# A gather ring of 16, 8, 13, 16 and 16 slots in place of 8

## What was changed

The ring has its own number of slots in each pass. It now lies behind the one-hot buffers and ahead of the region that the passes use for other things, and where it has more than 8 slots it goes on into that region. The other buffers are moved within the region so that the part that the ring takes is free in that pass. In pass 2, GpSimd waits ahead of group 8 for the last stores of pass 1, whose buffers lie under the later slots. SyncE counts landings for each slot from the numbers of all passes that share a semaphore.

```diff
-SLOTS = 8
+SLOTS = (16, 8, 13, 16, 16)
...
-RING, OHOT, BIGB = SLOTS * CH * TW * 2, OHB * GE * 2, 17416 * 4
+OHOT, RING, BIGB = OHB * GE * 2, 8 * CH * TW * 2, 17416 * 4
...
-        ringb = flat[:, 0:RING].bitcast(bf16)
-        ring = ringb.rearrange("p (s k c) -> p s k c", s=SLOTS, k=CH)
+        ring = flat[:, OHOT:OHOT + 16 * CH * TW * 2].bitcast(bf16).rearrange("p (s k c) -> p s k c", s=16, k=CH)
...
-        mx, xe = part(5 * SB, SB), part(6 * SB, SB)
+        mx, xe = part(0, SB), part(SB, SB)
...
+        def landings(p, g):
+
+            of = SLOTS[p]
+            return 16 * CH * (sum(G // SLOTS[b] for b in range(p // 3 * 3, p) if g % of < SLOTS[b]) + g // of + 1)
...
-                    slot, st = g % SLOTS, g // SG % 2
+                    slot, st = g % SLOTS[p], g // SG % 2
                     if g % SG == 0:
                         pool.wait_ge(staged[st], 16 * (p * (G // SG // 2) + g // SG // 2 + 1))
-                    if g >= SLOTS:
-                        pool.wait_ge(s["slots_free"], g - SLOTS + 1)
+                    if p == 2 and g == SLOTS[1]:
+
+                        for h in range(2):
+                            pool.wait_ge(b_st[h], 32 * (STEPS // 2))
+                    if g >= SLOTS[p]:
+                        pool.wait_ge(s["slots_free"], g - SLOTS[p] + 1)
...
-                    sp.wait_ge(landed[p // 3][g % SLOTS], CH * 16 * (G // SLOTS * (p % 3) + g // SLOTS + 1))
+                    sp.wait_ge(landed[p // 3][g % SLOTS[p]], landings(p, g))
...
-                    at_row = [g % SLOTS * (CH * TW * 2) + k * (TW * 2) for k in range(CH)]
-                    at_one = [v % OHB * (GE * 2) + (RING + k * P * 2) for k in range(CH)]
+                    at_row = [g % SLOTS[p] * (CH * TW * 2) + (OHOT + k * (TW * 2)) for k in range(CH)]
+                    at_one = [v % OHB * (GE * 2) + k * P * 2 for k in range(CH)]
```

More of the change, by code:

```diff
@@ L47 @@
 FLAT = 16512
-RING, OHOT, BIGB = SLOTS * CH * TW * 2, OHB * GE * 2, 17416 * 4
+OHOT, RING, BIGB = OHB * GE * 2, 8 * CH * TW * 2, 17416 * 4
 WLAST = (P - 1) * 2
-assert G % (2 * SG) == 0 and T % UT == 0 and 0 < LEAD and NS * SB * NBAT >= G2 * GE
+assert all(G % n == 0 for n in SLOTS) and G % (2 * SG) == 0 and T % UT == 0 and 0 < LEAD and NS * SB * NBAT >= G2 * GE
 assert E <= KC * P and G * GE <= KC * P and N < PAD and KC == 1 << LK and KC * P == 1 << NK
@@ L82, in gnn_kernel @@
         flat = sb("flat", [P, RING + OHOT + BIGB], u8)
-        ringb = flat[:, 0:RING].bitcast(bf16)
-        ring = ringb.rearrange("p (s k c) -> p s k c", s=SLOTS, k=CH)
-        ring3 = flat[:, 0:SLOTS * CH * F * 4].bitcast(fp32).rearrange("p (s k c) -> p s k c", s=SLOTS, k=CH)
-        ohs = flat[:, RING:RING + OHOT]
+        ring = flat[:, OHOT:OHOT + 16 * CH * TW * 2].bitcast(bf16).rearrange("p (s k c) -> p s k c", s=16, k=CH)
+        ring3 = flat[:, OHOT:OHOT + 16 * CH * F * 4].bitcast(fp32).rearrange("p (s k c) -> p s k c", s=16, k=CH)
+        ohs = flat[:, 0:OHOT]
         ohb = ohs.bitcast(bf16).rearrange("p (s k e) -> p s k e", s=OHB, k=CH)
@@ L135, in gnn_kernel, with past_ring @@
         tw = sb("tw", [P, B7, TW], bf16)
-        ea = [part(h * SB, SB) for h in range(2)]
-        pm = [part((2 + h) * SB, SB) for h in range(2)]
-        gate = [part(4 * SB + h * (SB // 2), SB // 2).bitcast(bf16) for h in range(2)]
-        mx, xe = part(5 * SB, SB), part(6 * SB, SB)
-        exo = [part((7 + 2 * h) * SB, 2 * SB).rearrange("p (h m c) -> p h m c", h=2, m=2 * BL) for h in range(2)]
-        assert 11 * SB <= 17416
[L145 to L154, removed]
+        ea = [part((6 + h) * SB, SB) for h in range(2)]
+        pm = [part((8 + h) * SB, SB) for h in range(2)]
+        gate = [part(10 * SB + h * (SB // 2), SB // 2).bitcast(bf16) for h in range(2)]
+        mx, xe = part(0, SB), part(SB, SB)
+        exo = [part((2 + 2 * h) * SB, 2 * SB).rearrange("p (h m c) -> p h m c", h=2, m=2 * BL) for h in range(2)]
+        assert 11 * SB <= 17416
+        def past_ring(p, row):
+            return max(0, -(-(SLOTS[p] * CH * row - RING) // 4))
+        assert past_ring(0, TW * 2) <= 6 * SB and SLOTS[1] * CH * TW * 2 <= RING
+        K0 = 17416 - 4 * KC - 3 * G * CH
+        keys = [part(K0, KC), part(K0 + KC, KC)]
+        src_k, dst_k = part(K0 + 2 * KC, KC).bitcast(i32), part(K0 + 3 * KC, KC).bitcast(i32)
+        src_f, dst_f = part(K0 + 2 * KC, KC), part(K0 + 3 * KC, KC)
+        L0 = K0 + 4 * KC
+        scol = part(L0, G * CH)
+        dst_t = part(L0 + G * CH, G * CH)
+        sidx = part(L0 + 2 * G * CH, G * CH).bitcast(i32)
+        assert past_ring(2, TW * 2) <= K0 and past_ring(4, TW * 2) <= L0
+        X0 = L0 - XR * CH * F3
+        exr = part(X0, XR * CH * F3).rearrange("p (s k c) -> p s k c", s=XR, k=CH)
+        assert past_ring(3, F * 4) <= X0
         h0 = part(0, T * F).rearrange("p (t c) -> p t c", c=F)
@@ L176, in gnn_kernel @@
         s_carry = sem("s_carry")
-        landed = [[sem(f"landed{a}_{i}") for i in range(SLOTS)] for a in range(2)]
+        landed = [[sem(f"landed{a}_{i}") for i in range(max(SLOTS))] for a in range(2)]
+        def landings(p, g):
+            of = SLOTS[p]
+            return 16 * CH * (sum(G // SLOTS[b] for b in range(p // 3 * 3, p) if g % of < SLOTS[b]) + g // of + 1)
         staged = [sem(f"staged{i}") for i in range(2)]
@@ L673, in product @@
                                 exr[:, ds(g % XR, 1), :, 0:F].rearrange("p o k c -> p (o k) c"),
-                                ring3[:, ds(g % SLOTS, 1), :, :].rearrange("p o k c -> p (o k) c"),
+                                ring3[:, ds(g % SLOTS[3], 1), :, :].rearrange("p o k c -> p (o k) c"),
                                 ALU.mult).then_inc(s3["slots_free"], 1)
@@ L922, in _, with summing @@
             pe.wait_ge(s_last, 1)
-            def summing(s, a, width):
+            def summing(p, a, width):
+                s = q[p]
                 def visit(g, v, first):
-                    at_row = [g % SLOTS * (CH * TW * 2) + k * (TW * 2) for k in range(CH)]
-                    at_one = [v % OHB * (GE * 2) + (RING + k * P * 2) for k in range(CH)]
+                    at_row = [g % SLOTS[p] * (CH * TW * 2) + (OHOT + k * (TW * 2)) for k in range(CH)]
+                    at_one = [v % OHB * (GE * 2) + k * P * 2 for k in range(CH)]
                     pe.compute_val(at_row[0] + FLAT)
@@ L978, in _ @@
                         features(n % 2).then_inc(f_mm, 1)
-                    ga = tile_sums(0, i, a, ga, 0, summing(q[0], a, D3))
+                    ga = tile_sums(0, i, a, ga, 0, summing(0, a, D3))
             credit(q[1], OHB)
@@ L989, in _ @@
                     hb, a7 = a // B7, a % B7
-                    ga = tile_sums(1, i, a, ga, 0, summing(s1, a, F3))
+                    ga = tile_sums(1, i, a, ga, 0, summing(1, a, F3))
                     if a7 - 1 in AT:
@@ L1046, in _ @@
                     hb = a // B7
-                    ga = tile_sums(2, i, a, ga, 0, summing(s2, a, F3))
+                    ga = tile_sums(2, i, a, ga, 0, summing(2, a, F3))
                     if a % B7 == B7 - 1:
@@ L1114, in _ @@
                     hb = a // B7
-                    ga = tile_sums(4, i, a, ga, 1, summing(s4, a, D3))
+                    ga = tile_sums(4, i, a, ga, 1, summing(4, a, D3))
                     if a % B7 == B7 - 1:
```

## The program it belongs to

```python
h = jnp.maximum(_layernorm(x, axis=-1), 0.0)
x = x + _L0_gnn_ref(h, L0_gnn_W, src, dst)      # segment_sum((h * W)[src], dst)
h = jnp.maximum(_layernorm(x, axis=-1), 0.0)
x = x + _L1_gnn_ref(h, edge_index, ...)         # two SAGE convolutions: two gathers and mean sums
h = jnp.maximum(_layernorm(x, axis=-1), 0.0)
x = x + _L2_gnn_ref(h, edge_attr_64, src, dst, ...)
    # eh = edge_h @ W_fcr.T; alpha = segment softmax of eh
    # agg = segment_sum(alpha * (z[src] + eh), dst)
h = jnp.maximum(_layernorm(x, axis=-1), 0.0)
x = x + _L3_gnn_ref(h, edge_index, ...)         # sums by source, of rows gathered by destination
```

## The kernel as it stood

| | |
|---|---|
| time, median of 3 runs (lowest to highest) | 13,080.92 us (13,052.07 to 13,097.42) |
| the profiled execution: its own time | 13,078.07 us |
| its span | 13,076.0 us |
| GpSimd busy | 7,988.9 us (61%) |
| VectorE busy | 3,860.0 us (30%) |
| TensorE matmuls busy | 3,818.7 us (29%) |
| gathers, line 283 | 8,320, mean 960 ns |
| gather queue, share of the 16 DMA engines | 14.6% |

### One profiled run, no edit

How to read it: one execution, slowest core, us unless ns; L and a number is a source line. 1 busy time by engine, 2 the same in 40 slices (tenths; PEclk the granted TensorE clock), 3 DMA queues, 4 the chain that set the end, 5 groups by cost and what they waited for, 6 DMA issues and landing times.

```text
span 13076.0 us, 84496 instructions
## 1 busy us (share of the span) xinstructions
PE 3818.7 (29%) x18630; PEld 2926.2 (22%) x18631; DVE 3860.0 (30%) x4123; ACT 565.7 (4%) x810; POOL 7988.9 (61%) x8343
## 2 busy tenths in 40 slices
PE   1232222233333333311121123444444431212122
PEld 0111111122222222211111113333343321111111
DVE  3232333333333333244334421222222221111111
ACT  0000000011111111100000000000000000000000
POOL 4666666655555555566666765555555556666666
PEclk7555655656666666655555556676666665555555
DMA  3333333333334333312332312222222221111111
GB/s 89 88 100 95 90 98 90 95 108 118 118 112 128 119 113 117 99 35 41 55 62 53 55 36 52 64 61 63 62 63 60 63 51 37 36 36 37 36 36 35
DMA packets 712000, 950.45 MB, mean 73 GB/s; under 512 B 289345, under 2 KB 504385, under 8 KB 709453
## 3 DMA queue, kind: packets, MB, share of 16 engines
q0 software_dynamic: 266240, 385.62, 14.6%
q10 hardware_dynamic: 208528, 441.95, 11.2%
q1 hardware_dynamic: 236931, 119.79, 3.2%
HBM read 739.75 MB, written 206.15 MB: 72 GB/s over the span
## 4 chain that ended last, share of the span: by engine, by line
another core or an unknown queue 50%; issue 21%; DVE 9%; PE 8%; DMA 3%; DVEq 3%; ACTq 2%; ACT 2%; SPq 1%; POOL 0%
PE pair L937 3%; DMA flat<-gate_d 3%; DVE flat L418 2%; DVE flat L581 1%; DVE flat L582 1%; PE wide L951 1%; ACT flat L831 1%; DVEq L418 1%; PE pair L1094 1%; PE flip L1003 1%; DVEq L215 1%; PE flip L1004 1%; DVEq L221 1%; ACTq L777 1%
## 5 line engine op out<-in xcount | busy, mean ns | idle before, releaser
L283 POOL DMA_INDIRECT flat<-table,stage x8320 | 7984.2, 960 | 5065.1 <-issue 2445.3
L937 PE MATMUL pair<-flat 128*128 x9760 | 1446.9, 318 | 4501.9 <-issue 2404.2
L937 PEld LDWEIGHTS pair<-flat 128*128 x9760 | 1119.4, 125 | 4902.9 <-issue 4844.5
L418 DVE TENSOR_TENSOR flat<-fixed,dcol 128x1024 f32 x915 | 1078.6, 1219 | 1850.1 <-remote 1116.4
L1094 PE MATMUL pair<-flat 128*128 x4880 | 1132.3, 399 | 1599.6 <-DVE flat L689 1354.6
L1094 PEld LDWEIGHTS pair<-flat 128*128 128x128 f32 x4880 | 1038.9, 240 | 1687.4 <-issue 1683.7
L460 DVE TENSOR_REDUCE batch<-pair 128x65 f32<-128x195 f32 (+1 forms) x392 | 139.4, 356 | 2695.0 <-remote 2096.7
L1003 PE MATMUL flip<-ident,flat 128*128 128x128 f32 x840 | 352.7, 422 | 1425.3 <-ACT flat L831 863.7
L951 PE MATMUL wide<-flat,wbd 128*128 128x512 f32 x840 | 556.5, 808 | 510.2 <-issue 254.9
L689 DVE TENSOR_TENSOR flat<-fixed,dcol 128x512 f32<-128x512 f32 x610 | 404.7, 687 | 843.2 <-remote 572.4
L418 DVE TENSOR_TENSOR flat<-fixed,flat 128x1024 f32 x305 | 361.2, 1220 | 808.3 <-remote 585.9
(11 more groups left out here) (143 smaller groups left out, 1949.8 us busy)
## 6 DMA issues: line engine op xcount, KB each, us to landing
flat<-table,stage POOLq DMA_INDIRECT x8320
flat<-in_ea ACTq DMA_DIRECT2D x140, 768.0 KB
ex_d<-flat ACTq DMA_DIRECT2D x140, 768.0 KB
flat<-ex_d SPq DMA_DIRECT2D x208, 512.0 KB
flat<-gate_d ACTq DMA_DIRECT2D x280, 192.0 KB
pm_d<-flat ACTq DMA_DIRECT2D x70, 768.0 KB
flat<-pm_d ACTq DMA_DIRECT2D x70, 768.0 KB
sort_d<-flat ACTq DMA_DIRECT2D x14, 1024.0 KB
```

The costliest lines, as they stand in the source:

```text
L283: pool.indirect_dma_start(out=to_row, out_offset=None, in_=tables[p], in_offset=bass.IndirectOffsetOnAxis(ap=stage[:, st, c:c + 1].bitcast ...
L418: V.tensor_tensor(ohb[:, ds(v % OHB, 1), :, :].rearrange("p o k e -> p (o k) e"), base, col[:, ds(g * CH, CH)].unsqueeze(2).to_broadcast([ ...
L937: mm = M(bank[a % 2][:, 0:width], flat[:, ds(at_one[k], P * 2)].bitcast(bf16), flat[:, ds(at_row[k], TW * 2)].bitcast(bf16)[:, 0:width], s ...
```

## A guess before measuring

The prediction took the gather ring to bound all five passes, with about 1568 us of slot stops where it grows. Taking off 0.56 of these, 13,081 - 880 gave about 12,200 us, range 11,800 to 12,650 us.

## On the chip

The edit cost 3.4% of the run time.

| | before | after |
|---|---|---|
| time, median of 8 runs each | 13,088.62 us | 13,540.72 us |
| ratio, 95% interval | | 1.0345, 1.0327 to 1.0362 |
| span of the profiled execution | 13,076.0 us | 13,502.1 us |
| GpSimd busy | 7,988.9 us | 8,009.1 us |

What follows compares the result with a forecast made beforehand.

Steps and rivals of the forecast that it cites:

- the forecast's sum: Whole kernel: 13,081 us less 880 us of stops taken off the path, about 12,200 us.
- GpSimd stops 2,327 us for slots: All five passes: GpSimd's stops with no slot free sum to 2327 us in 344 waits, 6.8 us each.
- pass 1's 759 us of them would stay: Pass 1 keeps 8 slots and its own 759 us of stops, leaving about 1568 us where the ring grows.
- the ring sets the pace of the passes: All five passes: the gather ring sets the pace; a group's 8 gathers take 10 us, and GpSimd stops without a slot.
- landings are reported late and in bursts: Seen in pass 4: data has moved yet no slot is free, so landings seem reported late, then several groups used at once.
- a ring of 16 halves the stops: Where the ring grows: about twice as many groups issued between stops, stops no longer than before, halving 1568 us.
- the whole 880 us: Gain forecast where the ring grows: 0.56 of the 1568 us of stops taken off the path.
- the lists limit the lead to 9 to 16 groups: Point against the gain: index lists, double-buffered by 8 groups and loaded only on a landing, limit the lead.
- pass 3 advances with the consumer: Point against the gain: in pass 3 the index lists and the ex loads advance with the consumer; no separate size given.
- The forecast's way to the slow side: Landings held back until issue stops, stops growing with the ring, list loads adding 300 us: 13,380 us; chance of slower 0.04.

## Review

### Why the prediction was wrong

The change made the kernel 3.45% slower (13,088.62 to 13,540.72 us), where 12,200 us was forecast, between 11,800 and 12,650.

**The main cause** is pass 3, which went from 2,705 to 3,031 us. With 16 slots GpSimd no longer stopped there for a slot, but for the next list of indices. There are two list buffers, a list covers eight groups, and SyncE asks for it only when it has passed on the last group of an earlier one; in pass 3 it does that at the pace of the consumers, VectorE and TensorE. So 91 stops of 7 us for slots (636 us) became 24 stops of 39 us for lists (946 us), of which 853 us went by before the list was asked for. With 8 slots in pass 3 and all else as in the change the kernel took 13,151 us, 389 us less, and pass 3 2,700 us. With 16 slots and four list buffers it took 13,178 us, and pass 3 2,689 us, with 85 stops for slots again.

**Why fewer and longer stops cost more** is read from counts and not tested by itself. The consumers of pass 3 go on for a few microseconds when GpSimd resumes, and then nearly stand. Count each stop with the 5 us behind it (the 5 us are chosen from the timeline): the kernel before had 89 x 5 + 615 = 1,060 us of such time, the kernel after 24 x 5 + 938 = 1,058, the one with only pass 3 put back to 8 slots 89 x 5 + 612 = 1,057, and the one with four lists 85 x 5 + 604 = 1,029 us. The sum hardly changes; 65 stops less lose 325 us that ran beside the issue, and the pass grew by 327. (A stop here is a pause of over 1 us between gathers, less the usual 0.3.) Only the changed kernel differs much in the number of stops, so the 5 us rests on that one comparison: with 6 us the first two sums would be 1,149 and 1,082 us.

**The rest of the loss** was not in the forecast's sum: the lead of a longer ring is given back at the end of each pass, where the next table waits for the consumers. The gaps behind the five passes grew by 131 us in all. When pass 3 had its 8 slots again they were still 81 us longer than before, about the 87 us that were left of the loss; with 4 slots in passes 0, 2 and 4 the gaps behind these were 17, 20 and 18 us, shorter than the 35, 29 and 22 us with 8.

Point by point:

- That GpSimd stops 2,327 us for slots, and that pass 1's 759 us of them would stay: right. Pass 1 took 2,821 us before and after.
- That the ring sets the pace of the passes: wrong. With 4 slots in place of 8 in three passes the kernel took the same time (1.0008). GpSimd does wait for slots, but the pace at which they come back does not follow from their number.
- That landings are reported late and in bursts: wrong. That was read from a stretch in which the DMA share was 0.03 and no slot was free (for the issue the forecast gave a share near 0.20; the stretch that it quoted had 0.27); it showed that the rows had moved, and not who was late. SyncE passed a group on 1.6 us after its last gather was issued. Late was TensorE's signal: in pass 4 VectorE, waiting, could read a sum 13 and 46 us after the recorded end of its last matmul. The Trainium skill (Perfetto Trace Analysis, Tensor Engine Instruction) says that a matmul's end in the profile is estimated, and that its semaphore goes out when PSUM has acknowledged the writes; this trace agrees that the end shown is not the time at which others can go on.
- That a ring of 16 halves the stops, "and a stop, being latency, should not lengthen": this step carried the whole 880 us and failed. Stops in passes 0, 2 and 4 sum to 881 us before and 834 us after, in 163 and 157 stops. In pass 4 rings of 4, 8 and 16 slots gave passes of 2,453, 2,404 and 2,396 us, and with 4 slots in passes 0, 2 and 4 the whole kernel took 13,080 us, 1.0008 of before. In pass 3 the stops were fewer, 24 for 91, but each was more than five times as long. The ring only sets how far GpSimd is ahead when it stops; once it is full, how often it stops is set by how the slots come back.
- That the lists limit the lead to 9 to 16 groups and that pass 3 advances with the consumer: both were named, and booked as a discount on the gain. They were the loss. The forecast's way to the slow side added 3 us for a list load at 104 lists, one for eight groups in four passes, and came to 13,380 us. The 3 us were nearly right (3.7 to 4.2 us from the request to the next gather), but the stop at a list was 39 us, because the request itself waited for the consumers; and there were 24 such stops, all in pass 3.

**What stays open** is why TensorE's signals come late while gathers are issued. When half of pass 4's gathers were left out and all matmuls kept, the pass fell from 2,404 to 1,282 us, so the consumers' own work is not the limit; yet it kept 244 us of stops. A fixed slower pace of TensorE during the issue would have given 1,600 to 1,800 us (an estimate from the one-hot builds counted in the kernel before), and no effect of the issue 1,040 to 1,100 us; neither fits. Nor is the lateness a fixed time. Over the 98 tiles of pass 4 VectorE read a sum a median of 25 us after the recorded end of its last matmul with 8 slots and with 16 (at most 65 and 87 us), 13 us with 4 slots (at most 35) and 11 us with half of the gathers (at most 31). With 4 slots the signals came sooner and the pass took no less time.

### What to carry to other kernels

A ring that is always full is not proof that it is too short: ask who returns its slots, and follow the signal of that engine, not the data. Before a buffer is made longer, look for the next limit on the same producer (here two lists of eight groups each, requested at the consumers' pace), for with it the pauses do not go away but change their number and length. When such a limit is a load, time the request and not only the load. A lead is worth nothing at a barrier: what a longer ring holds at the end of a pass is waited for there.

### What the runs showed of the hardware

While GpSimd issued gathers of 128 rows back to back (one every 1.25 us), the consumers made little progress: in two stretches of 80 us of issue in pass 3 they took up three groups each, in stops of 31 and 50 us five each. Signals of matmuls came long after the recorded end of the matmul: 46 us in both timelines of the kernel after, and up to 87 us in its pass 4, where the median over 98 tiles was 25 us from the recorded end to VectorE's reading. That the issue is the cause is not shown. The gathers' own data was not late: a group was passed on 1.6 us after its last gather had been issued, while the DMA share in a stretch of issue was 0.20.
